# A two-layer hybrid block on 8 cores: earlier weight blocks at two stage starts, no common end before the query stage, second feed-forward product by halves of 512 tokens

### What is the reference?

```python
x = x + linear_attention(layernorm(x))      # elu(Q)+1, elu(K)+1, KV and Z over the sequence
x = x + ffn(layernorm(x))                   # gelu(x @ w1 + b1) @ w2 + b2, 1024 -> 4096 -> 1024
x = x + softmax_attention(layernorm(x))     # causal, rope, keys and values from low-rank codes
x = x + ffn(layernorm(x))                   # the same weights
```

### Which lines change?

Three things. `ring_start` is called inside the chunk loops of `ctx` and `proj`, at chunk 6 of 8. Each C of a feed-forward now uses 24 blocks: the second product runs all eight output tiles for the first 512 tokens and then for the second, and loads its blocks once for each half; squares, sums, root and centring of the first half are done during the second half. `stage_end` behind feed-forward 0 is left out; in `zq` each engine waits for what it needs, TensorE for the norm chunk by chunk, the others in `ff_over`.

```diff
@@ ctx_sp (called with ring; the call of ring_start behind it is gone)
                         ).then_inc(k.sem(f"res_out{1 - b}"), 16)
+        if ch == 6:
+            ring_start(k, ring, 0)
@@ proj_sp (the same)
             load_x(ch + 1)
+        if ch == 6:
+            ring_start(k, ring, 1)
@@ ff_sp
+NBLK = 24
-    for n in range(NB, 64):
-        b = n % 16
+    for n in range(NB, 4 * NBLK):
+        b = n % NBLK
         src = k.w1b if b < 8 else k.w2b
...
-            q.wait_ge(k.sem("py_full"), ((r * 4 + C) * 8 + o - 7) * 2)
+            q.wait_ge(k.sem("py_full"), (r * 4 + C) * 16 + o - 7)
@@ ff_pool
-        for o in range(0, NT, 2):
-            g.wait_ge(k.sem("y_summed"), 16 * n + 2 * o + 4)
-            rows = dst[o * 128:o * 128 + 256, C * 1024:C * 1024 + 1024]
+        for i in range(4):
+            half, o = i // 2, i % 2 * 4
+            g.wait_ge(k.sem("y_summed"), 16 * n + 4 * i + 4)
+            rows = dst[o * 128:o * 128 + 512, C * 1024 + half * HALF:C * 1024 + half * HALF + HALF]
@@ ff_pe
+                if r == 1 and u < 256 + 3:
+                    t.wait_ge(k.sem("x3_summed"), 61 + u % 3)
...
-            if r == 0 and C > 0 and jt in (7, 15):
-                ln_sums((C - 1) * 2 + jt // 8)
+            if r == 0 and C > 0 and jt == 7:
+                ln_sums(C * 2 - 1)
         t.wait_ge(k.sem("h_acted"), (r * 4 + C + 1) * NJ * 2)
-        for ot in range(NT):
-            n = r * 64 + C * 16 + 8 + ot
-            t.wait_ge(k.sem(f"blk_in{n % NB}"), 16 * (n // NB + 1))
-            w = ring[n % NB]
-            for half in range(2):
-                u = ((r * 4 + C) * NT + ot) * 2 + half
+        for half in range(2):
+            for ot in range(NT):
+                n = (r * 4 + C) * NBLK + 8 + half * NT + ot
+                t.wait_ge(k.sem(f"blk_in{n % NB}"), 16 * (n // NB + 1))
+                w = ring[n % NB]
+                u = (r * 4 + C) * 2 * NT + half * NT + ot
...
+                if r == 0 and half == 1 and ot == 2:
+                    ln_sums(C * 2)
     if r == 0:
-        ln_sums(6)
         ln_sums(7)
@@ ff_act
             if r == 0 and C > 0 and jt == 2:
-                ln_square((C - 1) * 2)
+                ln_square(C * 2 - 1)
             if r == 0 and C > 0 and jt == 10:
-                ln_rstd((C - 1) * 2)
-                ln_square((C - 1) * 2 + 1)
-            if r == 0 and C > 0 and jt == 18:
-                ln_rstd((C - 1) * 2 + 1)
+                ln_rstd(C * 2 - 1)
...
+        if r == 0:
+            ln_square(C * 2)
+            ln_rstd(C * 2)
     if r == 0:
-        for i in (6, 7):
-            ln_square(i)
-            ln_rstd(i)
+        ln_square(7)
+        ln_rstd(7)
@@ ff_dve (ln_norm is split into ln_centre and ln_scale)
+                if r == 0 and half == 1 and ot == 3:
+                    ln_centre(C * 2)
+                if r == 0 and half == 1 and ot == 4:
+                    ln_scale(C * 2)
+            if r == 0:
+                v.drain()
+                ln_cast(C * 2 + half)
         if r == 0:
-            v.drain()
-            ln_cast(C * 2)
-            ln_cast(C * 2 + 1)
-            ln_norm(C * 2)
-            ln_norm(C * 2 + 1)
+            ln_centre(C * 2 + 1)
+            ln_scale(C * 2 + 1)
@@ ff
-    stage_end(k)
+    if r == 1:
+        stage_end(k)
@@ new, called first in zq_pool, zq_sp, zq_act and zq_dve
+def ff_over(eng, k):
+    eng.wait_ge(k.sem("py_full"), 64)
+    eng.wait_ge(k.sem("fln_done"), 16)
+    eng.wait_ge(k.sem("ff_out"), 64 * 4)
@@ zq_pe
+        if G == 3:
+            t.wait_ge(k.sem("fln_var"), 16)
...
+        t.wait_ge(k.sem("fln_done"), 8 + ch + 1)
@@ zq (the buffers are taken in an order in which the first ones don't lie over those of the norm)
+        m["pg"] = pg[1:] + pg[:1]
```

More of the change, by code:

```diff
@@ L524, in mln_tiles, with ctx_sp @@
     return m
-def ctx_sp(k, m):
+def ctx_sp(k, m, ring):
     q = k.nc.sync
@@ L706, in ctx @@
         ctx_pool(k, m)
-        ctx_sp(k, m)
-        ring_start(k, ring, 0)
+        ctx_sp(k, m, ring)
         ctx_pe(k, m)
@@ L765, in ff_sp @@
             q.wait_ge(k.sem("w2_cast"), 16 * 8)
-        C, o = divmod(n - NB, 16)
+        C, o = divmod(n - NB, NBLK)
         if o < 8:
@@ L774, in ff_sp @@
     for i in range(NB):
-        q.wait_ge(k.sem(f"blk_in{i}"), 16 * (r + 1) * 64 // NB)
+        q.wait_ge(k.sem(f"blk_in{i}"), 16 * (r + 1) * 4 * NBLK // NB)
 def ff_pool(k, m, r, src, dst, tail):
@@ L788, in ff_pool @@
         g.dma_start(chunked(m["xf"], 1024), feat(src, C * 1024, 1024)).then_inc(k.sem("ff_res_in"), 16)
-        for o in range(0, NT, 2):
-            g.wait_ge(k.sem("y_summed"), 16 * n + 2 * o + 4)
-            rows = dst[o * 128:o * 128 + 256, C * 1024:C * 1024 + 1024]
+        for i in range(4):
+            half, o = i // 2, i % 2 * 4
+            g.wait_ge(k.sem("y_summed"), 16 * n + 4 * i + 4)
+            rows = dst[o * 128:o * 128 + 512, C * 1024 + half * HALF:C * 1024 + half * HALF + HALF]
             g.dma_start(rows.rearrange("(t p) s -> p t s", p=128),
-                        chunked(m["xf"], 1024)[:, o:o + 2, :]).then_inc(k.sem("ff_out"), 16)
+                        chunked(m["xf"], 1024)[:, o:o + 4, half * HALF:half * HALF + HALF]
+                        ).then_inc(k.sem("ff_out"), 16)
     if r == 0:
@@ L819, in ff_pe @@
         for jt in range(NJ):
-            n = r * 64 + C * 16 + jt // 4
+            n = (r * 4 + C) * NBLK + jt // 4
             if jt % 4 == 0:
@@ L850, in ff_pe @@
                     hs = jt * 1024 + half * HALF
-                    ins = t.matmul(pyo[half][:, :], w[:, jt * 128:jt * 128 + 128],
+                    ins = t.matmul(pyo[ot % 2][:, :], w[:, jt * 128:jt * 128 + 128],
                                    h[:, hs:hs + HALF], start=(jt == 0), stop=(jt == NJ - 1))
                 ins.then_inc(k.sem("py_full"), 1)
+                if r == 0 and half == 1 and ot == 2:
+                    ln_sums(C * 2)
     if r == 0:
-        ln_sums(6)
         ln_sums(7)
@@ L863, in ln_square @@
         xs = chunked(m["xf"], 1024)[:, :, (i % 2) * HALF:(i % 2) * HALF + HALF]
-        a.wait_ge(k.sem("y_summed"), (i // 2 * NT + NT) * 2)
+        a.wait_ge(k.sem("y_summed"), (i + 1) * NT)
         if i > 0:
@@ L912, in ln_cast, with ln_centre @@
         ins.then_inc(k.sem("fln_cast"), 1)
-    def ln_norm(i):
+    def ln_centre(i):
         c0 = i * HALF
@@ L927, in ln_norm, with ln_scale @@
                             ALU.subtract)
+    def ln_scale(i):
+        c0 = i * HALF
         v.wait_ge(k.sem("fln_rstd"), 8 + i + 1)
@@ L942, in ff_dve @@
                 v.wait_ge(k.sem("py_full"), u + 1)
-                v.scalar_tensor_tensor(m["xf"][:, xs], m["pyo"][half][:, :],
+                v.scalar_tensor_tensor(m["xf"][:, xs], m["pyo"][ot % 2][:, :],
                                        k.b2_s[:, ot:ot + 1], m["xf"][:, xs], op0=ALU.add,
                                        op1=ALU.add).then_inc(k.sem("y_summed"), 1)
-        if r == 0:
-            v.drain()
-            ln_cast(C * 2)
-            ln_cast(C * 2 + 1)
-            ln_norm(C * 2)
-            ln_norm(C * 2 + 1)
+                if r == 0 and half == 1 and ot == 3:
[5 more added lines that the diff above has]
+                ln_cast(C * 2 + half)
+        if r == 0:
+            ln_centre(C * 2 + 1)
+            ln_scale(C * 2 + 1)
 def ff_ring(k, r):
@@ L1020, in zq_load_pool @@
         g.dma_start(m["vdec"][i][:, :], k.di["Vdec"][rs, :]).then_inc(k.sem("dec_in"), 16)
+def ff_over(eng, k):
+    eng.wait_ge(k.sem("py_full"), 64)
+    eng.wait_ge(k.sem("fln_done"), 16)
+    eng.wait_ge(k.sem("ff_out"), 64 * 4)
 def zq_pool(k, m):
     g = k.nc.gpsimd
+    ff_over(g, k)
     for b in range(2):
@@ L1051, in zq_sp @@
     q = k.nc.sync
+    ff_over(q, k)
     q.dma_start(m["cosr"][:, :], k.di["COSR"][:, :]).then_inc(k.sem("rope_in"), 16)
@@ L1153, in zq_act @@
     a = k.nc.scalar
+    ff_over(a, k)
     for G in range(1, 8 * NG, 2):
@@ L1166, in zq_dve @@
     v = k.nc.vector
+    ff_over(v, k)
     for G in range(0, 8 * NG, 2):
@@ L1192, in zq @@
         m["vst5"] = [w[:, :].rearrange("p (r t g d) -> p r t g d", r=8, t=4, g=3) for w in m["vst"]]
-        m["pg"] = [E(nc.psum_tensor(f"pg{i}", [128, 1024], F32)) for i in range(4)]
+        pg = [E(nc.psum_tensor(f"pg{i}", [128, 1024], F32)) for i in range(4)]
+        m["pg"] = pg[1:] + pg[:1]
         zq_pool(k, m)
@@ L1442, in attn, with proj_sp @@
     stage_end(k)
-def proj_sp(k, m):
+def proj_sp(k, m, ring):
     q = k.nc.sync
@@ L1551, in proj @@
         m["pr"] = [E(nc.psum_tensor(f"pr{i}", [128, 512], F32)) for i in range(4)]
-        proj_sp(k, m)
-        ring_start(k, ring, 1)
+        proj_sp(k, m, ring)
         proj_pe(k, m)
```

### What does the profiler show before the change?

How to read it: one execution, slowest core, us unless ns; L and a number is a source line. 1 busy time by engine, 2 the same in 40 slices (tenths; PEclk the granted TensorE clock), 3 DMA queues, 4 the chain that set the end, 5 groups by cost and what they waited for, 6 DMA issues and landing times.

```text
span 4048.8 us, 48989 instructions; the slowest of 8 cores (4028.0 to 4048.8 us)
## 1 busy us (share of the span) xinstructions
PE 3777.8 (93%) x17424; PEld 1507.3 (37%) x17424; DVE 1354.0 (33%) x1574; ACT 1810.8 (45%) x2360; POOL 175.6 (4%) x369
## 2 busy tenths in 40 slices
PE   5999997899999999798799999999988999999999
PEld 2433433344444444343222222222233444444444
DVE  3553677002112120333555465544447000000001
ACT  2230655312214041122799999999965302112130
POOL 1000000000000000100011011010100000000000
PEclk9999999999999999899899999999999999999999
DMA  9331565422323223444423112120148423242422
GB/s 167 78 69 21 111 144 147 150 95 92 125 104 115 104 94 115 86 153 154 128 61 72 49 46 67 46 65 9 52 140 239 144 94 135 85 155 84 146 80 77
DMA packets 138362, 414.74 MB, mean 102 GB/s; under 512 B 9999, under 2 KB 54671, under 8 KB 114834
## 3 DMA queue, kind: packets, MB, share of 16 engines
q1 hardware_dynamic: 108994, 312.76, 24.9%
q0 software_dynamic: 29136, 98.84, 10.6%
HBM read 338.44 MB, written 121.64 MB: 114 GB/s over the span
## 4 chain that ended last, share of the span: by engine, by line
PE 81%; DVEq 4%; ACT 4%; DMA 3%; DVE 3%; issue 2%; POOLq 1%; ACTq 1%; SPq 0%; POOL 0%
PE f1pyo L851 11%; PE f0pyo L851 11%; PE f1pph L831 11%; PE f0pph L831 11%; PE psc L1245 9%; PE py L1269 8%; PE py L1271 5%; PE pg L1106 3%; PE pg L247 3%; PE ppq L560 2%; DVEq L505 2%; ACT expb L1294 2%; DVEq L673 1%; PE pg L1095 1%; DMA xt<-xtok 1%
## 5 line engine op out<-in xcount | busy, mean ns | idle before, releaser
L1294 ACT ACTIVATE expb<-psc 128x1024 bf16<-128x1024 f32 (+3 forms) x1152 | 989.3, 1032 | 66.2 <-PE psc L1247 63.7
L831 PE MATMUL f0pph<-xnt,f0ring 128*128 128x512 bf16 x2048 | 452.9, 384 | 32.6 <-DMA f0ring<-w1b 16.5
L831 PE MATMUL f1pph<-xnt,f1ring 128*128 128x512 bf16 x2048 | 445.1, 380 | 22.3 <-DMA f1ring<-w1b 19.0
L1245 PE MATMUL psc<-qr,kr 64*128 64x512 bf16 (+3 forms) x1152 | 413.5, 359 | 50.9 <-ACT expb L1294 31.7
L851 PE MATMUL f0pyo<-f0h,f0ring 128*128 128x512 bf16 x2048 | 442.7, 379 | 4.7 <-ACT f0h L895 4.7
L851 PE MATMUL f1pyo<-f1h,f1ring 128*128 128x512 bf16 x2048 | 442.7, 379 | 4.6 <-ACT f1h L895 4.6
L1269 PE MATMUL py<-expb,vp 128*128 128x512 bf16 (+3 forms) x1152 | 430.2, 373 | 13.9 <-DVE yf L1327 11.1
L895 ACT ACTIVATE f1h<-f1pph,b_s 128x512 bf16<-128x512 f32 x256 | 175.6, 687 | 596.3 <-PE f1pph L831 596.2
L895 ACT ACTIVATE f0h<-f0pph,b_s 128x512 bf16<-128x512 f32 x256 | 173.6, 687 | 594.6 <-PE f0pph L831 594.5
L1247 PE MATMUL psc<-qr,kr 64*128 64x512 bf16 (+3 forms) x1152 | 427.2, 371 | 0.0
L1271 PE MATMUL py<-expb,vp 128*128 128x512 bf16 (+3 forms) x1152 | 418.6, 363 | 0.0
(11 more groups left out here) (146 smaller groups left out, 3327.3 us busy)
## 6 DMA issues: line engine op xcount, KB each, us to landing
scr<-p_xf SPq DMA_DIRECT2D x16, 2048.0 KB, 10.1
f0ring<-w1b SPq DMA_DIRECT2D x32, 1024.0 KB, 4.9
f0ring<-w2b SPq DMA_DIRECT2D x32, 1024.0 KB, 4.9
f1ring<-w1b SPq DMA_DIRECT2D x32, 1024.0 KB, 5.0
f1ring<-w2b SPq DMA_DIRECT2D x32, 1024.0 KB, 4.8
xt<-xtok SPq DMA_DIRECT2D x32, 512.0 KB, 8.6
p_xf<-xT SPq DMA_DIRECT2D x8, 2048.0 KB, 16.9
f0xf<-scr POOLq DMA_DIRECT2D x4, 4096.0 KB, 23.7
```

What stands on the lines that cost most here:

```text
L831: ins = t.matmul(pph[u % 3][:, :], w[:, ws:ws + 128], k.xnt[kt][:, c0:c0 + HALF], start=(kt == 0), stop=(kt == NT - 1))
L1245: t_.matmul(ps[:, c0:512], kr[0:64, tsl], qr[0:64, qs], start=True, stop=True, tile_position=(0, 0))
L1294: a.activation(eb[:, :, c0:512], ps[:, :, c0:512], AF.Exp, scale=0.125).then_inc(k.sem("e_done"), 1)
```

### How long did it take before?

| | before |
|---|---|
| median of 3 runs | 4043.45 us (4042.27 to 4608.98) |
| profiled execution, its own time | 4050.39 us |
| its span, slowest core | 4048.8 us (cores 4028.0 to 4048.8) |
| mean granted TensorE clock | 0.978 to 0.980 |
| TensorE busy | 3777.8 us, 93% |
| ScalarE busy | 1810.8 us, 45% |
| VectorE busy | 1354.0 us, 33% |
| moved by DMA | 414.74 MB, mean 102 GB/s |

### What was predicted before the run?

TensorE was taken to bound the feed-forward stages except at four places where it stands still; gains of 17 + 17 + 10 + 21.7 = 66 us give 3977 us, 1.6% less, range 3956 to 3996.

### What happened to the run time?

The kernel now needs 1.3% less time.

The changed kernel takes 3985.34 us (median of 4 runs, 3981.13 to 4009.11) where the kernel before takes 4043.34 us: 58 us or 1.4% less by the medians. The ratio of the means is 0.987, with a 95% interval from 0.9822 to 0.9917; it counts the changed kernel's run of 4009.11 us. The likeliest time on record was 3977 us.

The account below looks back on a forecast made before the run.

Parts of the forecast that it names:

- Stage starts: Both feed-forward stage starts: TensorE's waits of 19.0 and 16.5 us for the first ring block go; 17 us gained each.
- Norm in feed-forward 0: First feed-forward's layer norm: half of ScalarE's visits move into the second product, shortening TensorE's 16.1 us Gelu wait; 10 us gained.
- Query stage: Start of the query stage: TensorE waits for the weights alone, query product starts near 1684, not 1705.9; 21.7 us gained.
- Evacuation in time: Start of the query stage: evacuation, held until the last chunk's norm is done near 1682, comes in time.
- Price of loading twice: Second product: blocks loaded twice, one per 6.9 us instead of 13.8; at 4.9 us each the queue should keep pace.
- The strongest way to a slower kernel: Second product: 8.5 us per block beside stores costs 128 half-passes 1.6 us each, some 200 us: 4180 us; slower 0.03.

### Why was the prediction right in sum, and where a step missed?

**Main cause.** The kernel is 58 us (1.4%) faster because TensorE, which bounds it, no longer stands still at four places: 33 us come from ring blocks issued two chunks early, about 12 us from norm work of ScalarE that no longer holds back the Gelu in feed-forward 0, and 12 to 15 us from the query stage that starts without the common end. Built up part by part on the chip, the kernel takes 4012 us with the early blocks alone, 4000 us with the halves added, 3985 us with the common end left out too. The intervals of the last two steps overlap (ratios to before 0.9918, 0.9888 and 0.9870); their sizes rest on the traces as well. There feed-forward 0, from the bulk of its first product to its end, is 14.6 us shorter, and on all eight cores alike. The way from there to the query stage's second chunk is 15.2 us shorter on the slowest cores and 12.0 in the median of eight.

**Stage starts, forecast 17 us each: right.** The profiles give 16.7 and 15.9 us between the slowest cores (19 and 14 between the medians of eight, the same sum), the kernel with this part alone 33 us. TensorE had waited 16.5 and 19.0 us for the first block; now it waits in the second stage 2.6 us for the last sums that free the banks, and 1.7 us for the last squares.

**Norm in feed-forward 0, forecast 10 us: mechanism right, mis-sized.** The term was taken from a wait of 16.1 us. Between the profiles feed-forward 0 is 14.6 us shorter although it holds 3.5 us more of sums (16 matmuls, 2 x 1.73 us), so 18.1 us of standing and slow running went. A wait in the list isn't the whole price: in the kernel before, behind a stand of 3.9 us in the first product of C = 1, the granted clock was 0.50 for 5 us. And it wasn't the number of visits that cost: with a root and the squares of the next chunk done apart by two tiles, and no halves at all, the kernel gained 17 us over the early blocks alone; the first product of one C fell from 125.0 to 119.65 us. The forecast said that half of ScalarE's visits to the norm move away and that roots and squares no longer meet; only the second was needed.

**Query stage, forecast 21.7 us: the step that failed.** It said that TensorE waits for the weights alone, and counted as gained the whole lead of the product with the query weights, `wqp` (by its own figures, 1705.9 - 1684, that lead is 21.9 us). That product did start early, 23.3 us behind the last second product (1650.39 - 1627.12) where the forecast had 25.6, and 24 us earlier than before (1705.69, 47.3 behind). On this core it didn't wait for `wqp` at all: it followed at once on the product with `wz`, for whose weights TensorE had stood 4.7 us. But the sum ended at the product with `wqp`. The next one needs the decoder weights, issued last on the same queue; they landed 42 us behind the last second product, TensorE stood 6.8 us for what VectorE makes of them, and its next matmuls ran at half clock:

```profile
1664.00:1670.00 6.00, 0.42 (x2) 0.00 (x0) 0.53 (x1) 1.03 (x1) 0.00 (x0) 0.84 0.72 133
1670.00:1675.00 5.00, 3.76 (x10) 1.34 (x11) 3.13 (x4) 0.10 (x1) 0.00 (x0) 0.51 0.40 144
```

These are stretches of the changed kernel, from just before the end of the 64 matmuls with `wqp`. Each line gives the stretch and its length, then the busy us of TensorE, its weight loads, VectorE, ScalarE and GpSimd, then granted clock, DMA share and GB/s. Of 24 us gained, 15.2 were left at the second chunk, and in the median of eight cores 12.0. A part of this the change itself brought about: without the common end the 2 MB of rope tables are loaded beside the decoder weights, which then take 33.1 us to landing in place of 27.3. With the tables loaded later they took 27.1 us, and the kernel 3977.9 us in place of 3985.3. By the Trainium skill, "DMA: Bandwidth & Descriptors", section on queues, rings and completion order, each DMA engine takes turns between the queues that have work, a packet at a time; the trace agrees, the decoder weights having taken 33.1 us while another queue's 2 MB went through and 27.1 without them.

**Evacuation in time: right.** The norm of the last chunk ended at 1650.4, VectorE took its first buffer of the query stage at 1650.62, and the 64 matmuls with `wqp` ran through without a wait.

**Price of loading twice, forecast nothing: right.** Blocks landed in 4.8 to 4.9 us with one needed per 6.9; there is no wait for them, and without the second loading the kernel took 3986.45 us, the same. The strongest way to a slower kernel, 8.5 us for a block beside stores, didn't occur.

The forecast terms add up to 66 us, the profiles show 65.1 and the medians 58. In the profiles the misses nearly cancel: 4.6 us too little for feed-forward 0 (14.6 net of the moved sums against 10) and 2.7 us that no term had, against 6.5 us too much at the query stage and 1.4 us too much at the starts. That they cancel is luck. The 7 us between profiles and medians lie in the profiled execution of before, which was that much above its median.

**Open.** Whether the halves help the query stage was not run, nor was the kernel that leaves out the common end and moves the squares by two tiles in place of the halves. In the kernel before, the norm behind the last product ended 35 us after it, in the changed one 23 us after it, and evacuation waits for that; so without halves the query stage would probably start later. That is argued from the rows.

### What carries over to other kernels?

When a common end is taken away, follow each thing that it used to cover up, to the last load and not to the first, and look at what other transfers now run beside it. Before restructuring a loop to get work out of the way of an evacuating engine, look whether two pieces of that work merely meet: spreading them over the loop may gain the same. A stand of TensorE can cost more than its length: behind one of 3.9 us the clock was 0.50 for 5 us, behind one of 0.4 us it stayed at 1.00.

### What did the runs show of the hardware?

- A change of ScalarE's table cost 1.28 us and nothing around it in the kernel before: the load at 989.44 begins as the Gelu ends (988.74 + 0.69), and the logarithm starts at 990.74. The Trainium skill, "ScalarE: Activation LUTs", section "What ACT_TABLE_LOAD costs", gives 1283 ns for the load, with which the trace agrees, and about 1380 ns more of drain, which isn't seen here; two loads, root and squares together took 7.4 us. A root alone (a logarithm and an exponential), with both loads, made TensorE wait 0.4 us.
- GpSimd's drain at the common end took 32.4 us before. With the common end put back in the changed kernel it ended 38.8 us behind the last product (1632.24 + 31.62 against 1625.03), close to where the last decoder weights land (37.2 us with the tables loaded later). Its length follows their landing from core to core: 28.5 us where they took 25.3 (median), 31.6 where they took 28.1. So the drain may be a wait for its engine's own loads; that it waits for exactly these is not shown.
- A second loading of 67 MB, at 174 GB/s in place of 101 for one second product, changed neither TensorE's busy time there (114.9 us with it and 115.0 without, of 115) nor the kernel's time.
